# Routing, experts and collection in one block, with the first queries of attention loaded early

## The chip, the cores and the metric

The kernel runs on one core of a Trainium2 chip. The time is the device time of one execution in microseconds (us). Engines are named as in the profile: PE is TensorE (PEld its weight loads), DVE is VectorE, ACT is ScalarE, POOL is GpSimd, SP is SyncE; "PEq", "SPq" and so on are their instruction queues. Before the change the median of three runs is 1754.73 us (1754.27 to 1755.84).

## The reference

Input x is 32 sequences of 32 tokens with 512 features (1024 tokens). Four layers each add `ffn(cond(x))` to x:

```
x = x + ternary_ffn(long_convolution(x))            # layer 0
x = x + experts(paged_attention(x))                 # layer 1
x = x + dense_plus_16_adapters(per_sequence_lora(x))  # layer 2
x = x + bitlinear_ffn(weight_plus_label_lora(x))    # layer 3
```

The change lies in layer 1:

```
q, k, v = x Wq, x Wk, x Wv          # 32 query heads, 8 key/value heads of 128
q, k = rope(rmsnorm(q)), rope(rmsnorm(k))
keys, values = 512 cached ones (16 pages of 32, by the block table) + 32 new ones
o = softmax(mask(q keys / sqrt(128))) values ;  a = o Wo
selected = argmax(softmax(a gate_w.T + gate_b))     # one of 8 experts for each token
out = a expert_w[selected].T + expert_b[selected]
```

## The kernel before

**Blocks.** The program is a row of blocks. A block holds one instruction stream for each engine, kept in order by semaphores; at its end all engines meet, and the next block's first instructions start after that. Products that need full precision are made in three passes (`three_passes`, L120 to L122): high part times high part, and the two mixed ones.

**Projection (`project_phase`, block from about 275 to 586 us).** Ten groups of four heads, then two value groups, each over eight tiles of 128 tokens. Queries and new keys go to the DRAM scratch `qk_scr`; the value tiles are copied by ACT into the two buffers `q_vs` (L1030) and stored by SP to `v_scr` (L944). SP ends its stream by waiting for all stores of `qk_scr` and `v_scr`, so the block ends after the last of them has landed. Cached keys and values of batch 0 are loaded during this block (`CacheLoads`).

**Attention (`attention_phase`, 586 to 1228 us).** 256 units: 32 batches ("batch" is one sequence) times 8 key heads. A unit's way: ACT copies the keys' high part (L1326) and the queries' (L1335), DVE subtracts to get the low parts (L1389, L1395), PE scores (L120 to L122), DVE masks and takes the maximum (L1407), ACT exponentiates (L1343), POOL normalises (L1292), PE transposes (L1460) and, four units after the score, multiplies by the values (L1474). Each engine does a prologue and then its units in order. At the start SP issues, for batch 0, the new keys (L1246) and the queries (L1248) out of `qk_scr`, then waits for a clearing of the value pad by POOL (L1297), loads the new values (L1255), and does the same for batch 1 with 16 pages of cached keys (L1156). POOL, after that clearing, issues the four value gathers of batch 1 (L1167), before its first unit. For the later batches the gathers are issued between units 4 to 7 of the batch before. ACT's prologue is four query copies, then three key copies; it waits for the queries of batch 0. DVE's is four clearings of `a_ptn` (L1426), the mask (L1383), three query low parts, two key low parts.

**Output projection (1228 to 1417 us)** leaves the attention output as `x_tokens`, eight tiles of 128 tokens.

**Routing and experts (`expert_phase`, 1418 to 1537 us).** PE transposes each tile of tokens (L1694), ACT and DVE move it out (L1845, L1769), and PE multiplies it with the gate weights (L1700): four products per tile with the token tile as the stationary operand and 8 moving columns. They are plain float32 products, of which the profile shows two records each. DVE then works out, in a chain of small operations, the expert of each token, its rank and its slot (`slot_of`, L1802) and each slot tile's expert (L1808). POOL scatters the eight token tiles to their slots in DRAM (L1866). Beside that PE folds the layer 2 weights (L1718 to L1724: 16 records of 128x128, then six products of 512 columns). SP loads the weights of the first two slot tiles when their experts are known (L1657), waits for the scatter, reads the rows of tile 0 and 1 (L1660), and then loads all expert biases broadcast to 128 partitions (L1683, 2 MB) over `x_tokens`. The loop over 15 slot tiles is: weights and rows in, ACT high parts (L1854, L1856), DVE and POOL low parts (L1832, L1834, L1872), PE transposes the rows (L1745) and multiplies, DVE adds the bias (L1826), POOL stores the tile (L1878). Weights are double buffered; the loads of tile t wait for the splitting of tile t - 2.

**Collection (`collect_phase`, a block of its own, 1538 to 1557 us).** POOL gathers each token's row out of `y_slots` (L1904), PE transposes (L1916), DVE adds to the residual (L1924), ACT, DVE and POOL split it (L1934, L1898). Layers 2 and 3 follow.

## Time and profile before

| | us |
|---|---|
| median of 3 runs | 1754.73 |
| the profiled execution | 1757.58 |
| its span | 1755.5 |
| PE busy | 1618.2 (92%) |
| DVE / ACT / POOL busy | 1149.6 / 867.9 / 669.5 |

The page gives busy time by engine and by group of instructions; the timeline gives instructions in order of time with the idle time before them and what released it ("[idle before <-releaser]"); a row with a count ("x4") merges equal neighbours, and its duration is that of the whole row. The table by stretches has the granted PE clock as a share of 2.4 GHz: 1.00 is 2.4 GHz and 0.50 is 1.2 GHz. DMA issues are listed with their size and the time from issue to landing.

### The profile page before, as it was taken

How to read it: one execution, taken by the hardware profiler on the slowest of the kernel's cores; microseconds unless marked ns; L12 is line 12 of the kernel's file. 1: busy time of each engine (PE TensorE's matmuls, PEld its weight loads, DVE VectorE, ACT ScalarE, POOL GpSimd, SP SyncE). 2: the span in 40 equal slices, each digit the busy share in tenths (PEclk: the TensorE clock that was granted, in tenths of full speed). 3: DMA queues.
4: the chain of work that ended last, by engine and by line, in shares of the span. 5: the costliest groups of instructions: out<-in, count | busy, mean ns of one | idle time of the engine just before them, and what ended most of it. 6: DMA issues, size and time to landing. Idle time of an engine off the chain costs nothing. (4 is left out here: it accounts for less than half of the span.)

```text
span 1755.5 us, 34386 instructions
## 1 busy us (share of the span) xinstructions
PE 1618.2 (92%) x9904; PEld 1418.4 (81%) x9904; DVE 1149.6 (65%) x2924; ACT 867.9 (49%) x2027; POOL 669.5 (38%) x677
## 2 busy tenths in 40 slices
PE   4899897999999799999999999999899986779988
PEld 3788685888887699999999999998788874557767
DVE  6344547999993488888888888876644525652763
ACT  2211114554553599999999999987111114421110
POOL 0122125655653255555555555553322215540000
PEclk9899998999999899999999999999899978979999
DMA  4511255334433588788888888876554449720112
GB/s 157 198 48 48 83 169 192 116 119 126 131 109 134 184 262 299 265 278 298 284 269 283 292 290 266 285 258 191 175 144 136 126 157 331 291 73 25 60 48 90
DMA packets 222561, 319.97 MB, mean 182 GB/s; under 512 B 19906, under 2 KB 164962, under 8 KB 220452
## 3 DMA queue, kind: packets, MB, share of 16 engines
q1 hardware_dynamic: 201588, 243.97, 42.7%
q0 software_dynamic: 20912, 75.25, 12.7%
q8 instruction: 32, 0.52, 0.1%
q14 instruction: 29, 0.24, 0.0%
HBM read 265.06 MB, written 54.02 MB: 182 GB/s over the span
## 5 line engine op out<-in xcount | busy, mean ns | idle before, releaser
L1292 POOL TENSOR_SCALAR a_pn<-a_pr,a_rc 128x544 f32<-128x544 f32 x256 | 196.9, 769 | 277.5 <-DVE a_rc L1416 272.3
L1474 PE MATMUL a_oo<-a_ptm,a_vb 128*128 128x128 f32 x2048 | 271.5, 275 | 4.0 <-DMA a_vb<-in_v_rows,a_vidx 2.0
L1474 PEld LDWEIGHTS a_oo<-a_ptm,a_vb 128*128 128x128 f32 x2048 | 253.4, 191 | 7.8 <-issue 5.5
L1407 DVE CUSTOM_DVE_ANT_0 a_sm<-a_sc,a_mask 128x544 f32<-128x544 f32 x256 | 185.5, 724 | 53.1 <-PE a_sc L122 48.0
L1343 ACT ACTIVATE a_pr<-a_sm,a_mx 128x544 f32<-128x544 f32 x256 | 192.3, 751 | 53.6 <-DVE a_mx L1407 51.2
L1389 DVE TENSOR_TENSOR a_kl<-a_kb,a_kh 128x544 fp32r<-128x544 f32 x256 | 186.1, 727 | 0.5 <-ACT a_kh L1326 0.5
L120 PE MATMUL a_sc<-a_kh,xh 128*128 128x256 f32 (+1 forms) x512 | 169.6, 331 | 10.6 <-DVE a_kl L1389 10.6
L1326 ACT ACTIVATE a_kh<-a_kb 128x544 fp32r<-128x544 f32 x256 | 166.7, 652 | 0.0
L120 PE MATMUL q_acc<-q_wh,xh 128*128 128x512 f32 x384 | 159.4, 415 | 5.0 <-DVE q_wl L1046 4.2
L1460 PE MATMUL a_tpm<-ident_sb,a_pn 128*128 128x128 f32 x1024 | 154.2, 273 | 1.9 <-DVE a_ptn L1372 1.5
L122 PE MATMUL q_acc<-q_wh,xl 128*128 128x512 f32 x384 | 152.3, 397 | 0.0
L121 PE MATMUL q_acc<-q_wl,xh 128*128 128x512 f32 x384 | 152.1, 396 | 0.0
L1310 ACT ACTIVATE a_ptm<-a_tpm 128x512 f32<-128x512 f32 x256 | 150.5, 588 | 1.4 <-PE a_tpn L1461 1.3
L121 PE MATMUL a_sc<-a_kl,xh 128*128 128x256 f32 (+1 forms) x512 | 148.3, 290 | 0.0
L122 PE MATMUL a_sc<-a_kh,xh 128*128 128x256 f32 (+1 forms) x512 | 148.1, 289 | 0.0
L1167 POOL DMA_INDIRECT a_vb<-in_v_rows,a_vidx x128 | 133.1, 1040 | 25.9 <-issue 24.1
L971 POOL TENSOR_TENSOR q_qr<-q_qc,q_qs 128x512 f32<-128x512 f32 x80 | 103.5, 1294 | 102.5 <-PE q_tp L1118 76.7
L1460 PEld LDWEIGHTS a_tpm<-ident_sb,a_pn 128*128 128x128 f32 x1024 | 120.8, 142 | 2.4 <-issue 1.7
L120 PE MATMUL wo_acc<-slots_hi,wo_mh 128*128 128x512 f32 x256 | 102.7, 401 | 8.1 <-POOL slots_lo L533 8.1
L120 PEld LDWEIGHTS a_sc<-a_kh,xh 128*128 128x128 f32 x512 | 98.0, 191 | 14.6 <-DVE a_kl L1389 11.4
L533 POOL TENSOR_TENSOR slots_lo<-slots_raw,slots_hi 128x512 fp32r<-128x512 f32 x32 | 50.5, 1577 | 136.8 <-ACT slots_hi L529 136.8
L121 PE MATMUL wo_acc<-slots_lo,wo_mh 128*128 128x512 f32 x256 | 102.2, 399 | 0.0
(312 smaller groups left out, 3797.5 us busy)
## 6 DMA issues: line engine op xcount, KB each, us to landing
a_kb<-in_kT_pages SPq DMA_DIRECT2D x512, 128.0 KB, 4.6
qk_scr<-q_st SPq DMA_DIRECT2D x80, 256.0 KB, 2.3
gu_raw<-in_w_gu SPq DMA_DIRECT2D x33, 512.0 KB, 3.9
a_qk<-qk_scr SPq DMA_DIRECT2D x32, 512.0 KB, 6.1
o_scr<-a_ob SPq DMA_DIRECT2D x31, 512.0 KB, 4.5
rope<-in_w_e SPq DMA_DIRECT2D x30, 512.0 KB, 6.1
q_raw<-in_w_qkv SPq DMA_DIRECT2D x11, 1024.0 KB, 5.3
slots_raw<-in_w_o SPq DMA_DIRECT2D x32, 256.0 KB, 2.7
```

The source lines that it names most:

```text
L120: nc.tensor.matmul(out, w_hi, x_hi, start=start, stop=False)
L121: nc.tensor.matmul(out, w_hi, x_lo, start=False, stop=False)
L122: return nc.tensor.matmul(out, w_lo, x_hi, start=False, stop=stop)
L1167: self.nc.gpsimd.indirect_dma_start(self.values[s][:, j, :], None, self.d["v_rows"], bass.IndirectOffsetOnAxis(ap=self.rows[s][:, j:j + 1] ...
L1292: nc.gpsimd.tensor_scalar(pn[v][:], pr[v][:], rc[:, v:v + 1], 1.0, ALU.mult, ALU.mult).then_inc(normed, 1)
L1310: nc.scalar.activation(ptm[q][:], tpm[q % 2][:], ACT.Copy).then_inc(moved_m, 1)
L1326: nc.scalar.activation(pages(kh[v], 0, PAGES_ALL), kb[slot][:, :, h, :], ACT.Copy).then_inc(high, 1)
L1343: nc.scalar.activation(pr[v][:], sm[v][:], ACT.Exp, bias=mx[:, v:v + 1], scale=-1.0, accum_out=den[:, v:v + 1]).then_inc(exped, 1)
L1389: nc.vector.tensor_tensor(pages(kl[v], 0, PAGES_ALL), kb[slot][:, :, h, :], f32(pages(kh[v], 0, PAGES_ALL)), ALU.subtract).then_inc(low, 1)
L1407: nc.vector.tensor_tensor_reduce(out=sm[v][:], in0=sc[v][:, SCORES], in1=mask[s][:], scale=-ATT_SCALE, scalar=3e38, op0=ALU.add, op1=ALU.m ...
L1460: nc.tensor.transpose(tpm[v][:, j, :], pn[v][:, j * P:(j + 1) * P], g["ident"][:])
L1474: nc.tensor.matmul(oo[:, v, :], vb[s][:, j, h * D:(h + 1) * D], ptm[u % 4][:, j, :], start=j == 0, stop=False)
```

## The change

It has three parts.

1. **Start of attention.** The queries and new keys of batch 0 are issued by SP in the projection block, before its ninth value tile's store, after the stores of `qk_scr` have landed. SP no longer waits for the value stores at that block's end; it does so in the attention block ahead of the first read of `v_scr`. The value tiles are staged in the first columns of `rope` instead of `q_vs`. The value gathers of batch 1 move from POOL's prologue to units 4 to 7 of batch 0. The prologues of ACT and DVE are reordered.
2. **Routing.** The gate product has the gate weights (8 columns) as stationary operand and 512 tokens as moving columns: four products for each half of the tokens. ACT moves the result [8, 512] out and PE transposes it back, tile by tile. The biases are loaded as two rows (partitions 32 and 64) of the spare weight buffer, and PE spreads them over 128 partitions with eight products of one row; ACT copies each out. PE waits for all eight before it takes the first slot tile. The weights of slot tile 1 are loaded after the rows of tiles 0 and 1.
3. **Collection** becomes the tail of the same block: POOL waits for the last two stores itself.

```diff
@@ project_phase, SP @@
                 for n in range(NV):
                     grp, tile = divmod(n, TT)
+                    if n == NV // 2:
+                        for u in range(2):
+                            sp.wait_ge(stored[u], 16 * (NQ // 2))
+                        cache.load_new(sp, 0, 0)
                     sp.wait_ge(v_staged, n + 1)
-                    sp.dma_start(g["v_scr"][...], vs[n % 2][:]).then_inc(v_stored[n % 2], 16)
-                for u in range(2):
-                    sp.wait_ge(stored[u], 16 * (NQ // 2))
-                    sp.wait_ge(v_stored[u], 16 * (NV // 2))
+                    sp.dma_start(g["v_scr"][...], vs[n % 2]).then_inc(v_stored[n % 2], 16)
@@ CacheLoads @@
+    def load_new(self, sp, b, s):
+        projected = self.g["qk_scr"][at(b)].rearrange("o p g r -> (o p) (g r)")
+        queries = HK * REP * S
+        sp.dma_start(self.queries[s][:], projected[:, 0:queries]).then_inc(self.qk_in[s], 16)
+        sp.dma_start(self.keys[s][:, NPP].rearrange("p h k -> p (h k)"), projected[:, queries:]).then_inc(self.qk_in[s], 16)
@@ attention_phase, SP load @@
-                    (new keys and queries of every batch)
                     if not early(b, 1):
+                        cache.load_new(sp, b, s)
                         cache.load_keys(sp, b, s)
...
                     if early(b, 1):
                         sp.wait_ge(v_padded, 2)
+                        for n in range(2):
+                            sp.wait_ge(cache.v_stored[n], 16 * (HK // REP * TT // 2))
@@ attention_phase, POOL @@
-                    if h == 1 and not early(n, HK) and exists(n, HK):
+                    if h == 1 and exists(n, HK):
                         cache.take_rows(pool, i * 2 + (1 + s), 1 - s)
-                    if V_FROM <= h < V_FROM + VCH and not early(n, HK) and exists(n, HK):
+                    if V_FROM <= h < V_FROM + VCH and exists(n, HK):
                         cache.load_values(1 - s, h - V_FROM)
-                cache.take_rows(pool, 1, 1)
-                for j in range(VCH):
-                    cache.load_values(1, j)
@@ attention_phase, ACT @@
-                for n in range(Q_AHEAD):
-                    high_queries(n, 0, n, 0)
+                high_queries(0, 0, 0, 0)
                 for n in range(HIGH_AHEAD):
                     high_keys(n, n, 0)
+                    high_queries(n + 1, 0, n + 1, 0)
@@ attention_phase, DVE @@
+                take_length(0, 0)
+                low_queries(0, 0, 0)
+                low_keys(0, 0, 0)
+                make_mask(0, 0)
+                for n in range(1, LOW_AHEAD):
+                    low_queries(n, 0, n)
+                    low_keys(n, n, 0)
+                for n in range(LOW_AHEAD, QL_AHEAD):
+                    low_queries(n, 0, n)
                 for q in range(4):
                     nc.vector.memset(ptn[q][:], 0.0).then_inc(p_padded, 1)
-                (length, mask, three query and two key low parts)
@@ expert_phase, SP @@
+                for n, row in enumerate(BIAS_ROWS):     # (32, 64)
+                    half = d["L1_ffn_expert_b"][n * (E // 2):(n + 1) * (E // 2), :].rearrange("(o e) f -> o (e f)", o=1)
+                    sp.dma_start(spare[row:row + 1, 0:E // 2 * H], half).then_inc(e_bias_in, 16)
...
-                for t in range(2):
-                    (weights of tile t)
+                weights_of(0)
                 sp.wait_ge(scattered, 16 * TT)
                 rows(0, 0)
                 sp.wait_ge(folding, 1)
                 rows(1, 1)
-                sp.dma_start(bias, d["L1_ffn_expert_b"]....to_broadcast([P, EXPERTS * H])).then_inc(e_bias_in, 16)
+                weights_of(1)
@@ expert_phase, PE @@
+                def gate(half):
+                    pe.wait_ge(x_even, TT // 4 * (half + 1))
+                    pe.wait_ge(x_odd, TT // 4 * (half + 1))
+                    cols = slice(half * HALF, (half + 1) * HALF)
                     for k in range(KT):
+                        last = nc.tensor.matmul(pz_t[:, half, :], gw[:, k, :], x_t[:, k, cols], start=k == 0, stop=k == KT - 1)
+                    last.then_inc(products, 1)
+                def turn_back(half):
+                    pe.wait_ge(moved, half + 1)
+                    for t in range(half * TT // 2, (half + 1) * TT // 2):
+                        last = nc.tensor.transpose(pz[:, t, :], z_t[:, t * P:(t + 1) * P], g["ident"][0:E, 0:E])
...
+                for t in range(TT - 2):
+                    turn(t)
                 pe.wait_ge(w_in, 64)
+                gate(0)
+                for t in range(TT - 2, TT):
+                    turn(t)
+                gate(1)
+                turn_back(0)
+                turn_back(1).then_inc(logits, 1)
...                                                     # rank, folding as before
+                pe.wait_ge(e_bias_in, 32)
+                for e in range(E):
+                    row, at_col = BIAS_ROWS[e // (E // 2)], e % (E // 2) * H
+                    if e >= 2:
+                        pe.wait_ge(spread, e - 1)
+                    nc.tensor.matmul(py[e % 2], ones[row:row + 1, :], spare[row:row + 1, at_col:at_col + H], start=True, stop=True).then_inc(broad, 1)
+                pe.wait_ge(spread, E)
@@ expert_phase, ACT @@
+                for half in range(2):
+                    act.wait_ge(products, half + 1)
+                    nc.scalar.activation(z_t[:, half * HALF:(half + 1) * HALF], pz_t[:, half, :], ACT.Copy).then_inc(moved, 1)
...                                                     # in high_parts, after the weights of tile 0
+                    if early(t, 1):
+                        for e in range(E):
+                            act.wait_ge(broad, e + 1)
+                            nc.scalar.activation(bias[:, e * H:(e + 1) * H], py[e % 2], ACT.Copy).then_inc(spread, 1)
@@ expert_phase, POOL, after the last store; the other engines' parts of collect_phase follow likewise @@
+                for u in range(2):
+                    pool.wait_ge(e_stored[u], 16 * ((SLOT_TILES + 1 - u) // 2))
                 for t in range(TT):
-                    nc.gpsimd.indirect_dma_start(y[:, t, :], ...)
+                    nc.gpsimd.indirect_dma_start(y_rows[:, t, :], None, y_slots, ...slot_of[:, t:t + 1]...)
```

## Rows read from the trace of the kernel before

**Rows 1.** The page: busy time, share of the span, instructions

```profile
PE 1618.2 (92%) x9904; PEld 1418.4 (81%) x9904; DVE 1149.6 (65%) x2924; ACT 867.9 (49%) x2027; POOL 669.5 (38%) x677
```

**Rows 2.** Stretches: length, busy by engine, PE clock, DMA share, GB/s

```profile
583.00:592.00 9.00, 0.00 (x0) 0.00 (x0) 2.65 (x10) 2.02 (x7) 4.55 (x6) 0.67 0.58 189
608.00:616.00 8.00, 8.00 (x72) 7.96 (x72) 6.53 (x21) 7.09 (x21) 2.53 (x5) 1.00 0.48 148
1417.00:1438.00 21.00, 17.94 (x95) 17.73 (x96) 3.23 (x9) 2.85 (x5) 0.53 (x1) 0.63 0.84 304
1438.00:1463.00 25.00, 12.59 (x37) 8.13 (x38) 8.88 (x30) 2.49 (x3) 10.81 (x10) 0.64 0.58 202
1463.00:1534.00 71.00, 55.53 (x239) 41.29 (x237) 46.93 (x58) 36.81 (x43) 40.51 (x43) 0.95 0.87 317
```

**Rows 3.** Timeline, start of attention: start, length, engine, line, operation

```profile
575.09 8.73 SPq L944 DMA_DIRECT2D v_scr<-q_vs  x4
586.00 0.34 SPq L1246 DMA_DIRECT2D a_kb<-qk_scr  x1
586.00 1.84 POOL L1297 MEMSET a_vn<- 128x1024 f32 x2 [34.02 <-POOLq L915]
590.38 9.53 SPq L1156 DMA_DIRECT2D a_kb<-in_kT_pages  x16
590.44 0.91 ACT L1335 ACTIVATE xh<-a_qk 128x128 fp32r<-128x128 f32 x4 [6.97 <-DMA a_qk<-qk_scr]
591.25 1.74 ACT L1326 ACTIVATE a_kh<-a_kb 128x544 fp32r<-128x544 f32 x3
591.93 1.36 DVE L1389 TENSOR_TENSOR a_kl<-a_kb,a_kh 128x544 fp32r<-128x544 f32 x2 [0.45 <-ACT a_kh L1326]
592.71 0.58 PE L120 MATMUL a_sc<-a_kh,xh 128*128 128x256 f32 x1 [9.88 <-DVE a_kl L1389]
607.45 0.65 ACT L1326 ACTIVATE a_kh<-a_kb 128x544 fp32r<-128x544 f32 x1
```

**Rows 4.** DMA issues, 583 to 612, then 612 to 640 us: us to landing

```profile
a_kb<-in_kT_pages SPq DMA_DIRECT2D x16, 128.0 KB, 6.2
...
a_kb<-in_kT_pages SPq DMA_DIRECT2D x30, 128.0 KB, 4.3
```

**Rows 5.** Timeline, routing to the first slot tiles

```profile
1418.42 0.60 ACT L1845 ACTIVATE rope<-r_px 128x512 f32<-128x512 f32 x1 [0.97 <-PE r_px L1694]
1421.13 0.66 PE L1694 MATMUL r_px<-ident_sb,x_tokens 128*128 128x128 f32 x4 [2.30 <-DMA r_tile_no<-in_tile_no]
1438.42 0.23 DVE L129 TENSOR_TENSOR r_z<-r_pz,r_gb 128x64 f32<-128x64 f32 x1 [4.23 <-PE r_pz L1700]
1446.56 5.20 PE L1722 MATMUL r_fold<-lr_wb,slots_raw 128*128 128x512 f32 x8 [1.88 <-DVEq L1814]
1454.01 1.99 ACT L1854 ACTIVATE e_wh<-rope 128x1024 fp32r<-128x1024 f32 x2
1454.03 0.97 POOL L1866 DMA_INDIRECT x_slots<-x_tokens,slot_of  x1 [0.30 <-issue]
1459.62 0.81 SPq L1660 DMA_DIRECT2D slots_raw<-x_slots  x2
1462.34 1.97 PE L1745 MATMUL r_px<-ident_sb,slots_raw 128*128 128x128 f32 x8 [8.87 <-DMA slots_raw<-x_slots]
1476.11 0.47 PE L120 MATMUL e_py<-e_wh,slots_hi 128*128 128x512 f32 x1 [1.67 <-DVE slots_lo L1834]
```

**Rows 6.** Stretches during the folding and at the first expert product

```profile
1446.00:1448.00 2.00, 1.44 (x2) 0.84 (x3) 0.42 (x2) 0.00 (x0) 1.39 (x3) 0.50 0.82 219
1450.00:1452.00 2.00, 2.00 (x6) 0.83 (x5) 0.00 (x0) 0.00 (x0) 1.50 (x2) 1.00 0.98 373
1468.00:1470.00 2.00, 2.00 (x6) 1.32 (x4) 0.04 (x1) 0.00 (x0) 0.03 (x1) 0.50 1.04 358
```

**Rows 7.** Timeline, from the last store to the first gather

```profile
1538.05 1.04 POOL L1904 DMA_INDIRECT y_rows<-y_slots,slot_of  x1 [3.68 <-SPq L1900]
```

More of the change, by code:

```diff
@@ L884, in project_phase @@
         st = [c.sb(f"q_st{n}", [P, BPT, REP, S]) for n in range(2)]
-        vs = [c.sb(f"q_vs{n}", [P, W]) for n in range(2)]
+        vs = [g["rope"][:].rearrange("p c a t d -> p (c a t d)")[:, n * W:(n + 1) * W] for n in range(2)]
         eps = c.sb("q_eps", [P, 1])
@@ L899, in project_phase @@
         stored = [c.sem(f"qkv_stored{n}") for n in range(2)]
-        v_stored = [c.sem(f"qkv_v_stored{n}") for n in range(2)]
+        v_stored = cache.v_stored
         def rotary_steps(eng, step):
@@ L1142, in __init__ @@
         self.rows_taken, self.gate = c.sem("att_rows_taken"), c.sem("att_gate_pool")
+        self.queries = [c.sb("a_qk0", [P, HK * REP * S])]
+        self.qk_in = [c.sem(f"att_qk_in{n}") for n in range(2)]
+        self.v_stored = [c.sem(f"qkv_v_stored{n}") for n in range(2)]
     def second_slot(self, c):
@@ L1182, in attention_phase @@
         kb, vb, k_in, v_in = cache.keys, cache.values, cache.k_in, cache.v_in
-        qk = [c.sb(f"a_qk{n}", [P, HK * G]) for n in range(2)]
+        qk, qk_in = cache.queries, cache.qk_in
         vn = [c.sb(f"a_vn{n}", [P, HK * D]) for n in range(2)]
@@ L1631, in expert_phase, with low_part_of @@
             c.sem(f"expert_{n}") for n in ("bias_in", "gate", "w_hi", "w_lo", "w_lo_gpsimd", "turned", "x_hi", "x_lo", "done", "y_done"))
+        resid, g_xh, g_xl = g["resid"], g["xh"], g["xl"]
+        y_rows = room.rearrange("p (t f) -> p t f", t=TT)
+        c_y_in = [c.sem(f"collect_y_in{n}") for n in range(TT)]
+        c_turned, c_added, c_x_hi, c_x_lo_even, c_x_lo_odd = (c.sem(f"collect_{n}") for n in ("turned", "added", "hi", "lo_even", "lo_odd"))
+        def low_part_of(eng, t):
+            cols = slice(t * P, (t + 1) * P)
+            return eng.tensor_tensor(g_xl[:, :, cols], resid[:, :, cols], f32(g_xh[:, :, cols]), ALU.subtract)
         def expert_of(engine, t):
@@ L1639, in expert_phase @@
             c.sem(f"route_{n}") for n in ("w_in", "chain", "logits", "chosen", "ranked", "placed", "scattered", "zero_set", "x_zeroed"))
-        turned, x_even, x_odd = (c.sem(f"route_{n}") for n in ("turned", "x_even", "x_odd"))
+        turned, x_even, x_odd, products, moved = (c.sem(f"route_{n}") for n in ("turned", "x_even", "x_odd", "products", "moved"))
         mixing, weighted, folding, fold_hi, fold_lo = (
@@ L1751, in _ @@
                 product(SLOT_TILES - 1, (SLOT_TILES - 1) % 2)
+                for t in range(TT):
+                    pe.wait_ge(c_y_in[t], 16)
+                    if t >= 2:
+                        pe.wait_ge(c_added, t - 1)
+                    for k in range(KT):
+                        last = nc.tensor.transpose(px[t % 2][:, k, :], y_rows[:, t, k * P:(k + 1) * P], g["ident"][:])
+                    last.then_inc(c_turned, 1)
             @block.vector
@@ L1821, in add_bias @@
                     if early(t, 1):
[L1822 removed]
+                        dve.wait_ge(spread, E)
                     if not early(t, 2):
@@ L1839, in _ @@
                 add_bias(SLOT_TILES - 1, (SLOT_TILES - 1) % 2)
+                for t in range(TT):
+                    cols = slice(t * P, (t + 1) * P)
+                    dve.wait_ge(c_turned, t + 1)
+                    nc.vector.tensor_tensor(resid[:, :, cols], px[t % 2][:], resid[:, :, cols], ALU.add).then_inc(c_added, 1)
+                    if t % 2:
+                        dve.wait_ge(c_x_hi, t)
+                        low_part_of(nc.vector, t - 1).then_inc(c_x_lo_even, 1)
             @block.scalar
@@ L1858, in _ @@
                 run_steps(act, SLOT_TILES, 2, high_parts)
+                for t in range(TT):
+                    cols = slice(t * P, (t + 1) * P)
+                    act.wait_ge(c_added, t + 1)
+                    nc.scalar.activation(g_xh[:, :, cols], resid[:, :, cols], ACT.Copy).then_inc(c_x_hi, 1)
             @block.gpsimd
@@ L1929, in _ @@
-            @block.scalar
-            def _(act):
-                for t in range(TT):
-                    cols = slice(t * P, (t + 1) * P)
-                    act.wait_ge(added, t + 1)
-                    nc.scalar.activation(xh[:, :, cols], resid[:, :, cols], ACT.Copy).then_inc(x_hi, 1)
+                    pool.wait_ge(c_x_hi, t + 1)
+                    low_part_of(nc.gpsimd, t).then_inc(c_x_lo_odd, 1)
 def low_rank_phase(nc, d, g, lr, bias, following):
```

99 lines of the change are left out of this document (26 added, 73 removed).

## The prediction

> **What bounds the kernel now.** I read the page's busy times first: PE is busy 1618.2 of 1755.5 us [rows 1], so what can be won lies where PE stands still or runs at half clock. Next the table by stretches. In the body of attention PE is busy 8.00 of 8.00 us at clock 1.00 [rows 2]; nothing that the change does there can help. Between projection and attention PE does nothing for 9 us. From 1417 to 1438 it is busy 17.94 of 21 us, but at a mean clock of 0.63; with 1.00 at the start and 0.50 after, the split is 5.5 us and 15.5 us, so the gate products run at 1.2 GHz from about 1422.5. From 1438 to 1463 it is half idle at 0.64. In the expert loop the DMA engines are 0.87 busy at 317 GB/s [rows 2]. Then the timelines of these places [rows 3, 5]: the reader is to see which event ends each gap of PE.
>
> **Part 1, the start of attention.** SP's last value store is issued until 575.09 + 8.73 = 583.82, and the next block's first instructions come at 586.00 [rows 3]. Most of these 2.2 us is the store landing, for which SP waits. Without that wait the engines can meet as soon as the store is issued. No row shows this meeting without a landing ahead of it; it lies between 0 and 2.2 us after 583.82. I take 0.4, since a meeting is a few semaphore steps: the block opens at 584.2. ACT waited for the queries of batch 0 until 590.44, 4.44 us after the block opened; they now land some 10 us before it ends, under value products that keep PE busy, so that wait goes whole. From 590.44 PE's first score took 2.27 us more, behind four query copies (0.91), one key copy and one low part. Now one query copy (0.23) stands there, one key copy (1.74 / 3 = 0.58) and one key low part (1.36 / 2 = 0.68), and hand-overs: about 1.7. The first score starts near 585.9 instead of 592.71, 6.8 us earlier. DVE now clears its four pads behind that; it is ready for the first maximum about 0.15 us after the score is. That leaves 6.6.
>
> What is late next: the 16 key pages of batch 1. Their issue follows POOL's clearing (1.84 us, ends at 586.0) and the 2.54 us that lay between that end and the first page (587.84 to 590.38), in which SP still issues the same loads. So it starts at 588.6 and, at 9.53 us, ends at 598.1. The median page took 6.2 us to land beside the gathers of batch 1 and 4.3 in the later batches [rows 4]. With the gathers gone from there, 598.1 + 4.3 - 0.6 gives 601.8 at most; the SP issue may go faster than 9.53 as the queues are emptier. ACT needs them for the first key copy of batch 1, at 607.45 - 6.6 = 600.85 [rows 3]. A stall of 0 to 1 us, of which ACT's own slack hides a part; I charge 0.2. (With 6.2 it would be 2.8.) The stores of `v_scr`, now awaited in the attention block, land by 585.8, before the clearing ends: nothing. The gathers, four of about 1 us on POOL between units, do the same in all later batches, where PE stays fully busy; their values are needed by the multiplication four units into batch 1: nothing. The two loads put into the projection cost SP 0.8 us between value stores; that delays one store, and ACT needs that buffer two tiles later: nothing. Part 1: 6.4 us, between 3.8 (slow meeting or late pages) and 7.0.
>
> **Part 2, routing.** Before, PE waits 2.30 us for the small tables until 1421.13 and then goes tile by tile; DVE starts on the logits at 1438.42 [rows 5]. Now tiles 0 to 5 are transposed first. Two ping-pong buffers, with copies of 0.60 (ACT) and about 0.7 (DVE): the sixth is turned at about 1421.9. The eight new products move 512 float32 columns each, like the folding products: four of those took 5.20 us [rows 5], 1.30 each, during which the clock rose from 0.50 to 1.00 [rows 6]. Split by the two levels that is about 1.7 at half and 0.85 at full clock. No row shows a product with 8 stationary columns; I give it the folding product's time, and bound all eight by 6.8 (full) and 13.6 (half). The clock decides. It stayed at 0.50 while PE did the old gate products and transposes [rows 2], and it rose while PE did the folding products [rows 6], which the new ones resemble more. So I take the first four products at 5.2, like the folding, then two transposed tiles (1.2), the last copy and hand-over (0.8), four products at full clock (3.4), ACT's move and the last four small transposes (0.8 + 0.6): 12.0, logits at 1433.9, 4.5 us earlier. All at half clock: 13.6 + 1.2 + 0.8 + 1.4 + about 1 for slower transposes = 18.0, logits at 1439.9, 1.5 us later.
>
> From the logits the chain to the slots and the eight scatters keep their lengths. The last scatter is issued at 1455.0, but SP could read the rows only at 1459.62, 4.6 us later, because the DMA engines were full (0.98 at 373 GB/s [rows 6]) with 2 MB of weights beside the scatter. Only 1 MB stands there now, so I expect rows about 2 us sooner beyond the 4.5, near 1453. But PE does not need them then: the bias spreading is late next. ACT begins it after the first weights' high parts, which end at 1456.0 - 4.5 = 1451.5. Two products wait ready in PSUM; the other six follow in pairs behind copies of 0.60, at full clock 0.9 to 0.95 each, so the last copy ends about 1451.5 + 0.6 + 6 x 0.95 + 0.9 = 1458.7. That is 3.6 us before the first transposes of slot rows at 1462.34. The first expert product then ran at clock 0.50 [rows 6], about 5.4 us instead of 2.8; after the bias products, PE is warm, so another 2.6 is won: 6.2. The 2 MB broadcast of biases, which filled the queues ahead of the weights of tile 2, is gone; 1 MB for tile 1 comes in its place, with about 7 us until its use. Tile 2's product (1476.11 before) should start 6 to 7 us earlier, and from there the loop goes at the pace of its loads as before. I take 6.2, worked out above. Best case 8.5 (another 1 MB less at 350 GB/s is 3 us, most of it already in the above). Worst case, gate and bias at half clock: logits 1.5 later, bias end at 1457.5 + 0.6 + 6 x 1.7 + 1.2 = 1469.5, 7.2 us behind 1462.34, and the first expert product as slow as before: 7.2 us lost.
>
> A one-row product may be cheaper than a full one; if its cost shrank with its rows, the copies alone would pace the spreading, 8 x 0.6, and it would end about 2 us sooner. No row of this case shows a product of few rows. The Trainium skill speaks against such a discount: TensorE: Matmul & The Clock Gate, section "Why this matters for your kernels", says that a single product of 32 rows takes the same time as one of 128. By that rule the sum stays 6.2, with a discount it would be about 8.
>
> **Part 3, collection.** The first gather came at 1538.05, released by the meeting at the block's start [rows 7]. The gathers still wait for the last store to land; what goes is the meeting. By the 0.4 of part 1, and up to 1.0 with the restart of the queues, I take 0.7; between 0 and 1.2.
>
> **Sum.** 6.4 + 6.2 + 0.7 = 13.3 us. Against the profiled execution, 1757.58 us (span 1755.5 and 2.1 around it), that gives 1744.3. The median of the runs shown lies 2.85 lower; a difference carries over: 1754.7 - 13.3 = 1741.4.
>
> **Rivals.**
> (a) *Half a warm-up.* Either the gate products or the bias products stay at 1.2 GHz, since neither shape stands in any row and the clock under them is unknown. With the bias at half clock alone, the spreading ends at 1463.7, 1.4 us behind 1462.34, and the first expert product is as slow as before: 6.4 - 1.4 + 0.7 = 5.7 won, 1749. With the gate alone, the start of the loop is 2.6 late, the warm product wins 2.6 back, and the earlier weights decide little: 7 won, 1748. For it: the clock did stay at 0.50 in this very place [rows 2]. Against it: it rose during the folding just before the bias products [rows 6].
> (b) *The expert block returns what attention wins.* Both stay at half clock: 6.4 - 7.2 + 0.7 = 0, 1755.
> (c) *Slower.* The same mechanism, held longer: PE enters the slot tiles at 1.2 GHz and the clock rises only after the second or third, as each expert product costs 2.6 more; 7.2 + 5.2 lost against 7.1 won gives 1760. It decides from 1.0 us beyond case (b), for the 0.2% from 3.5. Against it: before, the clock rose by the end of the first expert product even from a cold start.
> (d) *Part 1 does not do what it says*: late key pages stall ACT (2.8 by the slow landing) and the meeting takes its 2.2 anyway, so attention wins only about 2, and the total is 9: 1746. For it is the 6.2 of [rows 4]; against it, that the gathers which caused it are moved away.
>
> **Chances.** Forecast 0.52; (a) 0.22; (b) 0.08; (c) 0.05; (d) 0.13. About 0.2% (3.5 us) is what a measurement of this kernel can tell from no change. Forecast, (a) and (d) are faster by more: 0.87; (b) within: 0.08; slower 0.05. The range reaches from all best bounds but one, 1737.5, to past (a), 1750.
>
> **What would show it.** PE's first score within 4 us of the last value product, not 9.9. In the stretch of the gate products a clock of 1.00 after the first few, and logits about 16 us after the block starts, not 20.7. ACT's eighth bias copy ending before the first slot transposes, within 26 us of the logits, and the first expert product at clock 1.00. The prediction is wrong if PE waits for ACT's key copy around unit 5 of attention, if the bias products show more than 1.3 us each, or if the pace of attention or of the slot tiles differs from before.

## The result, and the profile after

The changed kernel takes 1746.42 us (median of 5 runs, 1744.77 to 1749.71), the kernel before in the same comparison 1755.68 (1754.27 to 1756.80). The ratio is 0.9951, with a 95% interval from 0.9936 to 0.9965, so 8.6 us are won, between 6.1 and 11.2. A second comparison gave 0.9946 (0.9934 to 0.9958). The forecast was 1741.4, a gain of 13.3: the sign and the range hold, but a third of the gain is missing. The profiled execution has a span of 1744.7 us against 1755.5. Busy times hardly moved; on the page the PE line, which answers to [rows 1], is

```profile
PE 1624.9 (93%) x9880; PEld 1413.2 (81%) x9880; DVE 1148.0 (66%) x2924; ACT 873.5 (50%) x2037; POOL 668.0 (38%) x677
```

PE is busy 6.7 us longer with 24 records fewer, in a kernel that is faster. That sum does not tell why, since long products (gate weights against 512 tokens, biases) stand in the place of many short ones; the stretches below do.

**Start of attention.** The timeline of the changed kernel at the place of [rows 3]:

```profile
583.53 0.33 SPq L948 DMA_DIRECT2D v_scr<-rope  x1
584.28 1.84 POOL L1310 MEMSET a_vn<- 128x1024 f32 x2 [32.25 <-POOLq L915]
584.51 0.64 ACT L1336 ACTIVATE a_kh<-a_kb 128x544 fp32r<-128x544 f32 x1
585.19 0.72 DVE L1399 TENSOR_TENSOR a_kl<-a_kb,a_kh 128x544 fp32r<-128x544 f32 x1 [0.26 <-ACT a_kh L1336]
585.96 0.58 PE L120 MATMUL a_sc<-a_kh,xh 128*128 128x256 f32 x1 [3.09 <-DVE a_kl L1399]
```

SP's last value store ends its issue at 583.86. The block opens 0.42 us later, and the first score starts 1.68 us after that: 585.96 against 592.71, 6.75 us sooner. ACT's wait for the queries is gone, and behind the single key copy and low part nothing else is late.

**Routing and the first slot tiles.** The two kernels are compared from the moment their expert block opens, 1409.39 here and 1417.71 before, because everything that happened earlier drops out. The timeline that answers to [rows 5]:

```profile
1413.38 3.60 PE L1734 MATMUL r_two<-rope,r_gw 128*8 128x512 f32 x8
1423.60 0.23 DVE L129 TENSOR_TENSOR r_z<-r_pz,r_gb 128x64 f32<-128x64 f32 x1 [4.87 <-PE r_pz L1740]
1431.50 3.78 PE L1759 MATMUL r_fold<-slots_raw,lr_in 128*128 128x128 f32 x16 [5.16 <-DMA lr_in<-in_w_wb]
1436.17 3.70 PE L1763 MATMUL r_fold<-lr_in,slots_raw 128*128 128x512 f32 x8 [0.89 <-DVEq L1871]
1441.52 1.98 PE L1773 MATMUL r_two<-gu_raw,r_ones 1*128 1x512 f32 x4
1442.85 0.81 SPq L1690 DMA_DIRECT2D slots_raw<-x_slots  x2
1444.01 1.08 ACT L1926 ACTIVATE lr_in<-r_two 128x512 f32<-128x512 f32 x2
1444.65 9.25 PE L1773 MATMUL r_two<-gu_raw,r_ones 1*128 1x512 f32 x12 [1.16 <-ACT lr_in L1926]
1452.23 0.60 ACT L1926 ACTIVATE lr_in<-r_two 128x512 f32<-128x512 f32 x1 [1.11 <-PE r_two L1773]
1453.94 0.60 ACT L1926 ACTIVATE lr_in<-r_two 128x512 f32<-128x512 f32 x1 [1.11 <-PE r_two L1773]
1454.59 1.97 PE L1794 MATMUL r_px<-ident_sb,slots_raw 128*128 128x128 f32 x8 [0.69 <-ACT lr_in L1926]
```

DVE has the logits 14.2 us after the block opens; before it was 20.7. SP reads the first slot rows at 33.5 instead of 41.9. And yet PE turns them at 45.2, where it was 44.6: all 8.4 us are gone at that point. The last bracket says who took them: ACT's eighth bias copy. The last two of its lines (L1926) show its step, 1.71 us from copy to copy, of which 1.11 is waiting for a bias product. (One of the five such steps behind the third copy took 1.05 us, the others 1.70 to 1.71.) The table by stretches (length, busy of PE, PEld, DVE, ACT, POOL, granted clock, DMA share, GB/s) says why the product is slow:

```profile
1409.00:1425.00 16.00, 12.54 (x56) 5.32 (x56) 4.46 (x15) 3.57 (x7) 0.52 (x1) 1.00 0.82 278
1425.00:1435.00 10.00, 4.62 (x20) 4.42 (x20) 3.88 (x20) 0.00 (x0) 3.97 (x4) 0.50 0.78 256
1435.00:1445.00 10.00, 7.96 (x19) 3.15 (x18) 3.19 (x5) 3.38 (x5) 5.67 (x7) 0.99 0.79 287
1445.00:1463.00 18.00, 16.75 (x37) 8.95 (x36) 4.34 (x6) 8.07 (x13) 4.78 (x4) 0.53 0.53 177
```

The gate products never leave 2.4 GHz (in [rows 2] that stretch had 0.63). The folding starts at 1.2 GHz, comes back, and the clock falls once more during the third bias product (0.70 in the microsecond from 1445, 0.50 in the next): the rest of them and the first slot product are at 1.2 GHz. The bias adds of the last slot tile come 112.9 us after the block opens, before 115.1.

**Collection.** Before, from the last tile to the next block:

```profile
1532.85 0.69 DVE L1826 TENSOR_TENSOR lr_fa<-e_py,x_tokens 128x512 f32<-128x512 f32 x1 [2.79 <-PE e_py L122]
1555.12 1.26 POOL L1898 TENSOR_TENSOR xl<-resid,xh 128x512 fp32r<-128x512 f32 x1 [0.94 <-ACT xh L1934]
1557.39 0.76 PE L120 MATMUL l_acc<-xh,lr_hi_w_b 128*128 128x512 f32 x1 [3.74 <-PEq L1900]
```

and in the changed kernel:

```profile
1522.31 0.69 DVE L1883 TENSOR_TENSOR x_tokens<-r_two,lr_in 128x512 f32<-128x512 f32 x1 [2.79 <-PE r_two L122]
1525.80 1.03 POOL L1964 DMA_INDIRECT rope<-y_slots,slot_of  x1 [1.97 <-DMA y_slots<-x_tokens]
1535.21 3.47 DVE L1658 TENSOR_TENSOR xl<-resid,xh 128x512 fp32r<-128x512 f32 x1
1535.63 2.49 POOL L1658 TENSOR_TENSOR xl<-resid,xh 128x512 fp32r<-128x512 f32 x2
1542.84 1.26 POOL L1658 TENSOR_TENSOR xl<-resid,xh 128x512 fp32r<-128x512 f32 x1 [0.95 <-ACT xh L1935]
1547.01 0.77 PE L120 MATMUL l_acc<-xh,lr_hi_w_b 128*128 128x512 f32 x1 [5.64 <-PEq L1670]
```

The first gather comes 3.49 us after the last tile's bias add, where [rows 7] had 5.20: 1.7 won. But the next block's first product comes 24.70 us after that add, before 24.54. The gain is given back between POOL's last low part and the next block: 2.9 us from 1544.10, where it had been 1.0 from 1556.38. Of the instructions that end the block (durations in ns: least, median, most; then the start), POOL's is the last:

```profile
L1670 POOLq DRAIN  x1: 3912/3912/3912, 1542.8 to 1542.8; - x1
```

POOL's queue ends the block with a drain that begins with the last low part and lasts 3.9 us, where the same drain of the kernel before took 2.0.

**The books.** 6.75 us at the start of attention, 1.6 within attention, 2.1 in the expert block with the collection, 0.4 behind it: 10.8, the difference of the spans. The 1.6 are not the change's. The profile before has a short stretch at half clock between 1165 and 1175 that the one after lacks. It shows up again in one experiment that has the changed attention (bias_prod), another lies at 1241 in p23_only, in the output projection, and most profiles have none. Without it the profiles give about 9.2, next to the 8.6 of the runs.

### The profile page after: what moved, and what is told of

It is laid out like the page before. It is cut to its first block and busy times, and to the rows that moved or that the text cites. A ratio compares the mean times of both kernels' runs of the same rounds, so it can differ in the third digit from the quotient of the medians.

```text
span 1744.7 us, 34341 instructions
## 1 busy us (share of the span) xinstructions
PE 1624.9 (93%) x9880; PEld 1413.2 (81%) x9880; DVE 1148.0 (66%) x2924; ACT 873.5 (50%) x2037; POOL 668.0 (38%) x677
## 5 line engine op out<-in xcount | busy, mean ns | idle before, releaser
L1180 POOL DMA_INDIRECT a_vb<-in_v_rows,a_vidx x128 | 132.8, 1037 | 24.7 <-issue 23.8
```

Source lines behind the costliest of these rows:

```text
L1180: self.nc.gpsimd.indirect_dma_start(self.values[s][:, j, :], None, self.d["v_rows"], bass.IndirectOffsetOnAxis(ap=self.rows[s][:, j:j + 1] ...
```

## Experiments

In this table each time is counted from the opening of the expert block in that kernel's own profile. "Turned" is PE's first transpose of slot rows, "last tile" is DVE's last bias add or copy, "next block" is the first product behind the collection.

| kernel | ratio to before (95%) | turned | last tile | next block |
|---|---|---|---|---|
| before | 1 | 44.6 | 115.1 | 139.7 |
| changed | 0.9951 (0.9936 to 0.9965) | 45.2 | 112.9 | 137.6 |
| after_again | 0.9946 (0.9934 to 0.9958) | 47.1 | 115.4 | 140.1 |
| p1_only | 0.9966 (0.9954 to 0.9978) | 45.7 | 117.4 | 141.9 |
| p23_only | 0.9976 (0.9963 to 0.9989) | 44.3 | 114.0 | 138.7 |
| bias_dma | 0.9914 (0.9890 to 0.9938) | 35.6 | 109.0 | 133.7 |
| fold_first | 0.9926 (0.9901 to 0.9951) | 42.8 | 110.0 | 134.8 |
| warm | 0.9918 (0.9899 to 0.9938) | 43.5 | 109.8 | 134.5 |
| bias_prod | 0.9914 (0.9890 to 0.9939) | 36.0 | 107.2 | 131.9 |
| gathers_back | 0.9958 (0.9941 to 0.9974) | 47.2 | 116.3 | 141.0 |
| tail_dve | 0.9922 (0.9905 to 0.9939) | 47.2 | 115.0 | 134.8 |
| split_tail | 0.9918 (0.9901 to 0.9934) | 47.3 | 115.0 | 136.3 |
| prod_tail | 0.9884 (0.9868 to 0.9901) | 36.2 | 106.6 | 126.3 |

**The parts alone: p1_only and p23_only.** The change was cut in two: the edits in the projection and in attention, and those in the expert block.

> Only the edits at the start of attention (queries and new keys of batch 0 loaded during the value products, no wait for the value stores at the end of the projection, short prologues of ACT and DVE, batch 1's gathers moved). My reading of the changed kernel: 6.7 us of its gain are this part, so about 1749.0 beside 1755.7 (ratio 0.9962), and PE's first score at 586.0. The rival, that the trace's 6.7 us at this place are partly paid back later in attention: the first score at 586.0 too, but the last score less than 5 us earlier and a gain of 3 to 5 us.

> The kernel before with the edits to routing, bias spreading and collection alone. If the parts add up, it wins what is left of the changed kernel's 8.6 to 9.3 us, 2 to 2.5 us (ratio 0.9987): the slot tiles' first transposes some 45 us after the block opens, as late as before, the clock at half during the bias products. The rival, that routing's 6.5 us are worth their size and attention's gain is less than the trace says: 5 us or more.

Measured: 0.9966, so 6.0 us (3.9 to 8.1) for the first, 0.9976, 4.2 us (1.9 to 6.5) for the second. p1_only's first score is at 585.17, again 3.08 us after PE's last value product. From there to the opening of the expert block it is 823.2 us, in the changed kernel 823.4, before 825.0: nothing is paid back in attention. p23_only's slot rows are turned at 44.3, as late as before. The parts add up to 10, within their intervals; the runs can't tell 2 us from 4 for the second. Its rival, 5 us or more, lies inside the interval too and is not excluded.

**Is it the spreading? bias_dma.**

```
-  load two rows of biases; PE spreads each expert's row by a one-row product, ACT copies it out
+  sp.dma_start(bias[:], d["L1_ffn_expert_b"]...to_broadcast([P, EXPERTS * H]))   # behind weights_of(1)
```

> The changed kernel, but the biases come by one 2 MB broadcast DMA behind the first two tiles' weights, as before, and PE and ACT spread nothing. My theory, that the spreading at half clock is what PE's first slot tile waits for: the first transposes 8 us sooner after the block opens (37 us instead of 45.2), a gain at that place of which the 2 MB take back 3 to 5 us before tile 2's product; 2 to 4 us faster than the changed kernel, about 1743. The rival, that the rows or the weights are as late anyway: the transposes at 42 us or later and no gain, or 1 to 3 us slower for the 2 MB.

Measured: 0.9914, about 6 us faster than the changed kernel by the ratios, where 2 to 4 had been expected, 1741.4 us. The timeline:

```profile
1440.13 0.94 SPq L1687 DMA_DIRECT2D slots_raw<-x_slots  x2
1442.48 0.42 SPq L1713 DMA_DIRECT2D lr_in<-in_L_ffn_expert_b  x1
1442.81 1.43 PE L1785 MATMUL r_px<-ident_sb,slots_raw 128*128 128x128 f32 x8 [2.12 <-DMA slots_raw<-x_slots]
1454.02 0.69 DVE L1874 TENSOR_TENSOR x_tokens<-r_two,lr_in 128x512 f32<-128x512 f32 x1 [2.45 <-DMA lr_in<-in_L_ffn_expert_b]
```

The slot rows are turned 35.6 us after the block opens (it opens at 1407.25), as soon as they have landed: 9.6 us sooner than in the changed kernel. Against the first profile of the changed kernel 6.7 of these are left at the first bias add (46.8 after the opening for 53.5) and 3.9 at the last; against after_again the last comes 6.4 sooner. So the 2 MB cost twice. The first bias add waits 2.45 us for them, as the last line shows. The loop from there to the last bias add takes 62.2 us here, 59.4 and 60.7 in the two profiles of the changed kernel and 61.1 in gathers_back, 1.1 to 2.8 less. The theory holds, the rival (rows or weights as late anyway) falls. What the change put in the place of a 2 MB transfer cost more than the transfer.

**Is it the wait for the folding? fold_first.**

```
+  lr.load(sp, d)
   sp.wait_ge(zero_set, 1)
   sp.dma_start(x_slots..., zero...)      # 3.84 MB
-  lr.load(sp, d)
```

> The changed kernel with the folding's three loads (2.3 MB) issued ahead of the 3.84 MB zero fill of the slots instead of behind it. My theory, that PE's 5.16 us wait for the folding's second matrix let the clock fall and pushed everything behind it: PE folds right behind the ranks, some 26.5 us after the block opens less 1.5, ends folding at about 25 instead of 32.2 us after it; bias products follow before the weights come. The bias copies still stand behind the first weights' high parts on ACT (34.7 us), so the spreading ends about 3 to 5 us earlier only if the clock stays up, and not at all if PE idles before it; the zero fill lands 1 us later than the slots are known and delays the scatter by 1.5. Together 0 to 3 us faster than the changed kernel. The rival, that the fill is what the scatter waits for: rows 3 us later and no gain.

Measured: 0.9926, about 4 us faster than the changed kernel by the ratios, whose intervals overlap, and 2.8 by the first profiles. The timeline:

```profile
1425.11 3.21 PE L1759 MATMUL r_fold<-slots_raw,lr_in 128*128 128x128 f32 x16
1430.71 5.40 PE L1763 MATMUL r_fold<-lr_in,slots_raw 128*128 128x512 f32 x8 [2.39 <-DVEq L1871]
1431.93 1.09 POOL L1943 DMA_INDIRECT x_slots<-x_tokens,slot_of  x1 [23.02 <-DMA x_slots<-slots_raw]
1448.81 0.60 ACT L1926 ACTIVATE lr_in<-r_two 128x512 f32<-128x512 f32 x1 [1.11 <-PE r_two L1773]
1450.52 0.60 ACT L1926 ACTIVATE lr_in<-r_two 128x512 f32<-128x512 f32 x1 [1.11 <-PE r_two L1773]
```

PE's wait for the second matrix is gone and the folding begins 16.7 us after the block opens. It ends at 29.5 though, not at 25. Between its two parts PE now waits 2.39 us for DVE, which is still at the slots (0.89 in the changed kernel), and the four products behind that take 5.40 us instead of 3.70, for most of which the clock is 0.50. The scatter starts at 23.5 instead of 20.7, released by the zero fill, as the rival says; but it is not what the slot rows wait for, the copies are. They start 2.7 us sooner (at 1440.25, 31.9 after the opening, for 34.6) and their turn is still 1.71. So the folding's wait costs the late start, not the slow turn.

**Is it the clock? warm.** Only PE's idle time is filled; the results of the five products are read by nobody.

```
+  for n in range(3):   # ahead of the wait for the folding's matrices
+      nc.tensor.matmul(px[0]..., before[:], xt[:, n % TT, :], start=True, stop=True)
...
+  if e == 2:           # behind the first two bias products
+      two more
```

> The changed kernel with five more products on PE whose results nobody reads, each 128 x 512 from tiles already in place: three in the 5.16 us that PE waits for the folding's second matrix, two behind the first two bias products, where PE waits 2.0 us for ACT. My theory, that PE's idle time let its clock fall from 1445.5 on and that the fall alone makes a bias copy's turn 1.70 us instead of 0.95: with the gaps filled the clock stays at 1.00 behind the folding, the six later turns take 0.95 to 1.0 each, the first transposes of slot rows come 41 us after the block opens instead of 45.2 to 47.2, the first slot product runs at full clock, 3 to 5 us faster than the changed kernel. The rival, that the turn's 1.70 us come from the hand-over between PE and ACT or from a one-row product that is slow at any clock: the turns stay at 1.6 to 1.7 us though the clock shows 1.00, and the time is the same.

Measured: 0.9918, about 5 us faster than the changed kernel by the ratios, with more work on PE. ACT's bias copies in its timeline, and two stretches (columns as above):

```profile
1445.51 0.60 ACT L1931 ACTIVATE lr_in<-r_two 128x512 f32<-128x512 f32 x1 [1.41 <-PE r_two L1778]
1446.37 0.60 ACT L1931 ACTIVATE lr_in<-r_two 128x512 f32<-128x512 f32 x1 [0.26 <-PE r_two L1778]
1447.32 0.60 ACT L1931 ACTIVATE lr_in<-r_two 128x512 f32<-128x512 f32 x1 [0.35 <-PE r_two L1778]
1448.45 0.60 ACT L1931 ACTIVATE lr_in<-r_two 128x512 f32<-128x512 f32 x1 [0.53 <-PE r_two L1778]
1450.15 0.60 ACT L1931 ACTIVATE lr_in<-r_two 128x512 f32<-128x512 f32 x1 [1.11 <-PE r_two L1778]
1451.86 0.60 ACT L1931 ACTIVATE lr_in<-r_two 128x512 f32<-128x512 f32 x1 [1.11 <-PE r_two L1778]
```

```profile
1438.00:1447.00 9.00, 9.00 (x21) 3.11 (x19) 3.05 (x3) 4.66 (x7) 3.96 (x4) 1.00 0.66 254
1447.00:1454.00 7.00, 6.31 (x14) 2.99 (x14) 0.00 (x0) 2.72 (x5) 0.00 (x0) 0.55 0.20 81
```

Both turns stand side by side in one run: 0.86 and 0.95 us at clock 1.00, 1.70 and 1.71 at 0.50. The rival (hand-over, or one-row products that are slow at any clock) falls. My theory holds only in half: that filling the gaps would keep the clock up. It fell between 1447 and 1448.5 with PE busy all the time, so PE's idle time is not all that the clock follows here; what else it is stays open. The slot rows are turned at 43.5, where the two profiles of the changed kernel have 45.2 and 47.1 and I had expected 41, and the first slot product still runs at 0.50.

**Were the moved gathers needed? gathers_back.**

```
   for n in range(2):
       nc.gpsimd.memset(vn[n][:], 0.0)
+  cache.take_rows(pool, 1, 1)
+  for j in range(VCH):
+      cache.load_values(1, j)
```

> The changed kernel with batch 1's value gathers back ahead of POOL's first unit. My prediction had it that beside these gathers the key pages of batch 1 land late (6.2 us instead of 4.3) and ACT's first key copy of batch 1 waits for them: first score as early as in the changed kernel (1.7 us after the block opens), then a stall of PE of 1 to 3 us about eight units in, 1 to 2.8 us slower than the changed kernel. The rival, that this edit is worth nothing: the same time within 1 us and no idle stretch of PE there.

Measured: 0.9958, 1 to 2 us slower than the changed kernel by the ratios, which the intervals don't separate. By the profile the distance from the first score to the opening of the expert block grows from 823.4 to 825.4 us. The issues of batch 1's key pages with their landing, and the timeline of POOL and PE:

```profile
L1169 SPq DMA_DIRECT2D a_kb<-in_kT_pages x16: 332/338/609, 587.9 to 596.4; - x16
DMA to landing us min/median/max: 5.1/6.1/7.5
```

```profile
590.00 0.95 POOL L1180 DMA_INDIRECT a_vb<-in_v_rows,a_vidx  x1 [0.30 <-issue]
591.08 1.42 POOL L1305 TENSOR_SCALAR a_pn<-a_pr,a_rc 128x544 f32<-128x544 f32 x2
591.87 1.11 PE L1476 MATMUL a_tpm<-ident_sb,a_pn 128*128 128x128 f32 x4 [1.23 <-POOL a_pn L1305]
```

The pages land after 6.1 us (2.6 in the changed kernel), as I had feared in rival (d), but ACT never waits for them. The 2 us have another cause: POOL's first normalization stands behind the four gathers in its own queue, and PE waits 1.23 us for it. Behind that wait PE's clock comes up 12.8 us after the first score, where the changed kernel has 9.5. In the kernel before the late first score had hidden those gathers: they end at 594.1, and its first normalization starts at 597.2. So this edit is worth its place only because the start became faster, and my forecast had given the wrong reason for it.

**The collection: tail_dve and split_tail.** In tail_dve DVE makes all eight low parts; split_tail is that kernel with the collection in a block of its own again.

```
   DVE:   if t % 2: ...low_part_of(nc.vector, t - 1)     ->   if t: ...low_part_of(nc.vector, t - 1)
-  POOL:  for t in range(1, TT, 2): ...low_part_of(nc.gpsimd, t)
```

> The changed kernel with the four low parts of the collected rows that POOL makes at the block's end given to DVE. My theory: POOL's pair of low parts (2.49 us) holds up DVE's own (3.47 instead of 0.69 us), and POOL's 3.9 us drain can only start after its last one, so the block ends 2.9 us after it. With DVE alone, 16 operations of 0.69 end near 1542.5 and POOL's drain, begun after the last gather (1535.6), is over by then: from the last tile out to the next block's first product 21 us instead of 24.7, 3 to 4 us faster. The rival, that the block's end costs its 3 us whatever stood before it: 0.5 to 1 us faster, the next product 23.8 us after the last tile.

> tail_dve with the collection taken out again into a block of its own, as in the kernel before: so the meeting ahead of the first gather alone. My theory: the changed kernel's first gather was 1.7 us sooner after the last tile (3.49 instead of 5.20 us), and POOL's longer drain at the block's end took it back; tail_dve hides the drain, so the meeting is now worth its 1.7 us: from the last tile out to the next block's first product 21.2 to 21.7 us instead of 19.8, 1.5 to 2 us slower than tail_dve. The rival, that the drain follows POOL's gathers in either form and the meeting is free: 19.8 to 20.3 us, the same time.

Measured for tail_dve: 19.7 us from the last tile to the next block's first product, 5.0 less than the changed kernel. POOL's drain at the end of its block, and the timeline of the two ends:

```profile
L1670 POOLq DRAIN  x1: 12508/12508/12508, 1529.0 to 1529.0; - x1
```

```profile
1524.12 0.69 DVE L1883 TENSOR_TENSOR x_tokens<-r_two,lr_in 128x512 f32<-128x512 f32 x1 [2.80 <-PE r_two L122]
1542.04 1.47 DVE L1658 TENSOR_TENSOR xl<-resid,xh 128x512 fp32r<-128x512 f32 x2
1543.84 0.77 PE L120 MATMUL l_acc<-xh,lr_hi_w_b 128*128 128x512 f32 x1 [2.47 <-PEq L1670]
```

POOL's drain starts while its gathers are still under way and ends at 1541.5, 2 us before DVE is done. Now 0.33 us lie between the last operation and the next block. No low part takes more than about 0.7 us; in the changed kernel one took 3.47, while POOL ran two of its own, and in the kernel before one took 3.49 in the same way. The Trainium skill, GPSIMD Engine Reference, section 1 (Specifications), says that POOL's access to SBUF is shared with VectorE and that DVE instructions with two SBUF inputs contend for it. Its rule and the trace agree: the low part reads two tiles of SBUF.

split_tail: 21.3 us, 1.6 slower than tail_dve in the profile; the runs (0.9918 and 0.9922) don't resolve that. Its first gather comes 5.21 us after the last tile, as before:

```profile
1526.29 0.69 DVE L1876 TENSOR_TENSOR x_tokens<-r_two,lr_in 128x512 f32<-128x512 f32 x1 [2.79 <-PE r_two L122]
1531.50 1.03 POOL L1948 DMA_INDIRECT rope<-y_slots,slot_of  x1 [3.68 <-SPq L1944]
1547.62 0.76 PE L120 MATMUL l_acc<-xh,lr_hi_w_b 128*128 128x512 f32 x1 [2.44 <-PEq L1944]
```

So the meeting that the change removed is worth 1.7 us, and the changed kernel hands it back to POOL's drain. Why that drain lasts 2.6 us beyond the last low part in one block, and 0.7 in two, was not tried.

**Better than both: bias_prod and prod_tail.** The biases stay as eight rows. Each slot tile's product begins with two more, against a one-hot matrix that DVE makes per tile; prod_tail adds tail_dve's edit.

```
+  nc.tensor.matmul(py[u], picked[u], b_hi, start=True, stop=False)     # picked: 8 x 128, row of the tile's expert = 1
+  nc.tensor.matmul(py[u], picked[u], b_lo, start=False, stop=False)
...
-  nc.vector.tensor_tensor(y[u], py[u], bias[:, bass.ds(expert * H, H)], ALU.add)
+  nc.vector.tensor_copy(y[u], py[u])
```

> The changed kernel, but nothing is spread over the partitions: the eight biases stay as eight rows, and each slot tile's product begins with two more products (high and low part of the biases) against a one-hot matrix of the tile's expert, 2 x 0.22 us of PE per tile in a loop that goes at the pace of its loads. DVE copies PSUM out where it added the bias. My theory (spreading at half clock held the first slot tile, and the 2 MB broadcast cost the loop of bias_dma 2.8 us, 62.2 against 59.4 us from the first to the last tile): first transposes 35.6 us after the block opens as in bias_dma, last tile out at 104 to 107 us (bias_dma 109.0, changed kernel 112.9), so 6 to 9 us faster than the changed kernel, 1738 to 1740. The rival, that the loop is bound by PE once the loads are early: 15 x 0.44 = 6.6 us come back on top, last tile out at 110 or later, 1742.

> bias_prod and tail_dve together. If both theories hold their gains add: 9 to 13 us faster than the changed kernel, 1734 to 1737, ratio to the kernel before 0.988 to 0.990. If both rivals hold: 3 to 5 us faster, 1742.

bias_prod: 0.9914, 1741.9 us. The last tile is out at 107.2, the upper end of what I expected; its loop from first to last tile takes 61.9 us, no less than bias_dma's 62.2. So the broadcast is gone and the loop is hardly shorter, with two more products in each tile; what was won over bias_dma lies at the first tile, out at 45.3 instead of 46.8. The 59.4 us on which I had built was the low end of a spread, since the same loop took 60.1 in tail_dve and 61.1 in gathers_back. The time is not the 1738 to 1740 that I had expected, and by the runs no better than bias_dma's. prod_tail: 0.9884 (0.9868 to 0.9901), median 1735.9 against 1756.5. That is 20.4 us faster than the kernel before, and its interval lies below the changed kernel's. In its profile 126.3 us lie between the opening of the expert block and the next block, of 137.6 to 140.1.

**The spread of the block: after_again.** The changed kernel itself.

> The changed kernel itself once more, for the spread of its expert block, which in gathers_back and tail_dve (same code up to the last tile) put the last tile out 115.0 to 116.3 us after the block opens, and in the changed kernel's first profile at 112.9. If the first profile was at the low end: first transposes of slot rows at 45 to 47.3 us and last tile out at 113 to 116, the next block's first product 24.7 us after it in any case, and a ratio to the kernel before of 0.995 to 0.996.

Measured: 0.9946, slot rows turned at 47.1, last tile at 115.4, next block 24.7 us later. The first profile was at the low end. Over the six profiles with this routing and spreading in full (changed, after_again, p23_only, gathers_back, tail_dve, split_tail) the slot rows are turned at 44.3 to 47.3 and the last tile is out at 112.9 to 116.3, median 115.0; with the old routing it was 115.1 and 117.4. Of the expert block's 6.2 us forecast, 0 to 2 arrived by the profiles. The runs of p23_only, with the collection in them, allow 1.9 to 6.5.

## Why the prediction came out as it did

**Start of attention: right in sum and in its large steps.** 6.4 forecast, 6.75 measured between the first scores, and p1_only's 6.0 us in the runs. The meeting took 0.42 us (0.4), from there to the first score 1.68 (1.7). The 0.2 charged for late key pages did not come: they landed after 2.6 us, not 4.3. Rival (d) is out in both of its halves; that its 1746 is the measured time is chance.

**Gate products: better than forecast.** I took 5.2 us for the first four, which is about two of them at half clock. All eight ran at 1.00, at 0.9 us each. PE came to them from six tiles of transposes with no wait for the small tables between; whether that kept the clock up was not tried. Logits at 14.2 us after the opening against 16.2 forecast. It bought nothing, because of the next step.

**Bias spreading: the step that failed.** The forecast let ACT begin at 33.8 us and need 7.2 us for eight copies, at 0.95 us a turn, and end at 41.0. It began at 34.6 and needed 10.5, and ended at 45.15. Of the 4.1 us, 0.8 are the late folding and 3.3 the turns of 1.70 us at 1.2 GHz (in after_again the copies begin at 35.8 and end at 47.0). The last six bias products took 9.25 us, 1.54 each, beyond the 1.3 that the prediction itself had named as a sign of being wrong. Rival (a) had this within a microsecond: half clock, spreading done at 46.0 (45.8 by its own terms), first slot product as slow as before. The argument that I set against it, that the clock had risen during the folding just before, was true and not enough. The folding did bring the clock up, and the first two bias products ran at 1.00. What failed is that it would stay there for the other six: it fell at about 1445.4, less than 1 us after PE had come back from 1.16 us of waiting for ACT. What brought it down stays open, since in warm it fell without such a gap. A second, smaller thing I had never asked: when the folding would get its matrices. Its loads sit behind a 3.84 MB fill, and PE waits 5.16 us for them. The old tile-by-tile gate products had hidden those loads; making the logits 6.5 us faster laid the wait bare. warm and fold_first each give back part of it, bias_dma all of it.

The price of one one-row product was right: 1.98 us for two at full clock, 0.99 each, beside 3.70 for four full ones in the folding, 0.93 each. Here the trace agrees with the rule of the Trainium skill that the prediction cited from TensorE: Matmul & The Clock Gate, "Why this matters for your kernels": few rows are no cheaper.

**The slot loop: followed from that.** Tile 2's product was to start 6 to 7 us earlier. It started 57.3 us after the opening instead of 58.4, so 1.1; in the other five profiles 56.0 to 59.2. The loop did not keep its old pace either, as the prediction had it: from the first to the last bias add it takes 59.4 to 61.3 us in the six profiles, with the old routing 62.3 and 63.2. That gave back what the late first tile had cost. It fits the missing broadcast (62.2 us in bias_dma, which has it), but nothing else was varied to show it.

**Collection: a mis-read end.** The meeting was worth 1.7 us, more than the 0.7 that I took and more than the 1.2 that I gave as its bound. But I looked only at the start of the collection, and the change also moves POOL's drain, which had ended the block before, to its other end. Net −0.2, where the forecast had +0.7.

Together: 6.4 forecast and 6.75 got; 6.2 and 0 to 2; 0.7 and −0.2. That makes 6.6 to 8.6, next to the runs' 8.6 (6.1 to 11.2). The range held because it was drawn past rival (a); part 2, nearly half of the forecast gain, went rival (a)'s way.

## What to carry to other kernels

When a step is made faster, ask of every transfer that was hidden under it when it lands now: the folding's matrices were on nobody's path until the routing ran 6.5 us ahead. Before a DMA is replaced by work of PE, price that work at both clocks, and see what PE does in the microseconds ahead of it; here the 2 MB transfer held the first bias add for 2.45 us and cost the loop perhaps 1.1 to 2.8, its replacement held the first slot rows for 9.6, and with the transfer back the kernel was about 6 us faster. And when two blocks are joined, look at what each engine's queue still has to drain at the new end: the engine that issued the DMAs should finish its own work first, not last.

## What the runs showed of the hardware that I had not expected

- The clock fell from 1.00 to 0.50 inside an unbroken run of PE work (9.00 busy of 9.00 us, then the fall, in warm). Products of one row were what PE did there.
- A short stretch at half clock in the midst of attention, where PE is otherwise at 1.00 throughout, comes in some profiles and not in others of the same attention (kernel before near 1170; bias_prod near 1160, where the nine others with its start of attention have none), and moves everything behind it by up to 1.7 us. Times of one stage are best counted from that stage's own opening.
- POOL's drain at a block's end took 2.0 us in the block with gathers alone, 3.3 in the block with stores alone, 3.9 with both, the first and the last with a low part of 1.26 inside; once POOL had nothing to do behind its gathers, the drain (12.5 us long, in tail_dve) ended 2 us before DVE's last operation and held nothing up.
- The same expert block, instruction for instruction up to there, put out its last tile between 112.9 and 116.3 us after its opening, a spread as large as most effects in question.
